# GNN and FFN layer on one core: where beta is added and in which order VectorE prepares the next tile

## The chip, the cores and the metric

The kernel runs on one core of a Trainium2 chip. The metric is the device time of one execution in microseconds. TensorE multiplies matrices, VectorE, ScalarE and GpSimd (POOL) do elementwise work, SyncE issues most of the DMAs.

## The reference

```python
x = x + gnn(layernorm(x)); x = x + ffn(layernorm(x))       # x: 1250 x 512, float32
# gnn, with h = layernorm(x):
msg   = h[dst] @ W_neigh.T + b_neigh                       # 20000 edges, dst sorted
neigh = segment_sum(msg, src) / max(degree(src), 1)
y     = h + relu(h @ W_self.T + b_self + neigh)
gnn   = (y - mean(y)) * rsqrt(var(y) + 1e-5) * gamma + beta
# ffn: router over 64 experts, top 2 with their probabilities as gates (capacity 512 each),
#      one shared pair of weights: gelu(x @ w1.T + b1) @ w2.T + b2, summed with the gates
```

## The kernel before

The 1250 nodes are ten tiles of 125 rows (TILES, counter t). Instead of gathering 20000 messages, the kernel makes one message per node (g = h times W_neigh) and a 1250 x 1250 matrix of edge counts, and multiplies the two. The time has two halves. This change lies in the first one, up to about 100 us, in which h, both weight products and the counts are made; then ten sums over neighbours and the feed-forward part follow.

**Work of the first half.** For each tile t, VectorE takes mean and variance of x (`stats_x(t)`: a bn_stats at L801 and a small aggregate at L802), GpSimd makes 1/sqrt(var + eps) of it (`inv_std`, L337 and L338), and VectorE writes h = (x - mean) * rstd (`norm_x(t)`, L795, out h_all). TensorE transposes h (`turn_h`, into PSUM tile p_T), ScalarE takes the float16 high half of the transposed tile and VectorE the low half (`turned_low_h(t)`, L798, out hT). TensorE then multiplies it by the neighbour weights (first product, L552 to L558, into p_G) and by the self weights (second product, into p_S), 13 matmuls of 512 columns each. ScalarE copies p_G to g_hi, and VectorE writes the rest g_lo (`message_low(t)`, L798). The counts come from one-hot matrices: VectorE compares keys with places (`one_hots(duo)`, two instructions at L884, a row part and a column part, in float16 from SBUF), TensorE multiplies the parts (L569, 4 duos or two "quads" are 16 matmuls), ScalarE copies the result and SyncE writes it to DRAM and loads it back as rows of the count matrix. The one-hots have six buffers. GpSimd also adds beta to x in place (`x_all`, L366, 125 x 512 float32), which is needed only in the second half, after h has been made of that tile. VectorE also splits three weights of the feed-forward part into halves (`split_lo`, L798, w_lo and wr_lo).

**Order.** Each engine has a list written out by hand, and semaphores join them. TensorE's loop over t (L626) is: first product of t, BEFORE[t] quads of counts, transpose of tile t + 1, second product of t, AFTER[t] quads. The first product of t waits for hT's low half of t and for g_lo of t - 1. VectorE's loop (L918) has for each t from 1: message_low(t), for t up to 2 turned_low_h(t + 1), norm_x(t + 2), for t over 2 turned_low_h(t + 1), then one-hots for BEFORE[t + 1] quads, stats_x(t + 3), a weight split in some rounds (w1 at t = 4, router at t = 5, w2 at t = 6), and one-hots for AFTER[t + 1] quads. Ahead of the loop stand norm_x(2), four duos of one-hots (for the first two quads) and stats_x(3). GpSimd's loop (L362) is inv_std(t + 3), then the addition of beta to tile t, after a wait on the arrival of beta and gamma (`affine_in`, L361). In-order engines mean that each addition stands behind the inv_std ahead of it, which waits for the statistics of a later tile.

```python
BEFORE = [0, 0, 1, 2, 1, 2, 1, 2, 2, 1]
AFTER = [0, 2, 2, 2, 2, 2, 2, 2, 2, 0]
```

Of the kernel before, what the change touches and what calls it, by code (L numbers as in the profile page):

```python
# [8 lines left out]
TILES = N_NODES // ROWS  # L9
PAIRS = TILES // 2  # L10
KC = DIM // 128
# [42 lines left out]
def gnn_ffn(nc, x, windows, dst_samples, src, dst, w_neigh_t, w_self_t, biases, gamma, beta,  # L54
# [10 lines left out]
    with ExitStack() as ctx:  # L65
        def sb(name, shape, dt=f32):
            return ctx.enter_context(nc.sbuf_tensor(name, shape, dt))
# [4 lines left out]
        def sem(name):  # L72
            return ctx.enter_context(nc.semaphore(name))
# [16 lines left out]
        w2_raw = sb("w2_raw", [128, FC, DIM])  # L90
# [4 lines left out]
        w2_hi, w2_lo = sb("w2_hi", [128, FC, DIM], f16), sb("w2_lo", [128, FC, DIM], f16)  # L95
# [37 lines left out]
        mv = sb("mv", [ROWS, 2, 2])  # L133
        rstd = sb("rstd", [ROWS, 2, 1])
        ve = sb("ve", [ROWS, 2, 1])
# [94 lines left out]
        var_done, rstd_done, h_done, xb_done = sem("var_done"), sem("rstd_done"), sem("h_done"), sem("xb_done")  # L230
# [86 lines left out]
        def _(pool):  # L317
            steps = [0]

            def chain(ins):  # L320

                steps[0] += 1
                ins.then_inc(pool_step, 1)
                pool.wait_ge(pool_step, steps[0])
# [10 lines left out]
            def inv_std(var_sem, rstd_sem, mean_var, v_e, r, t):  # L335
                pool.wait_ge(var_sem, t + 1)
                chain(pool.tensor_scalar(v_e[:, t % 2, :], mean_var[:, t % 2, 1:2], LN_EPS, None, ALU.add))  # L337
                pool.tensor_tensor(r[:, t % 2, :], v_e[:, t % 2, :], minus_half[:, 0:1], ALU.pow).then_inc(rstd_sem, 1)  # L338
# [20 lines left out]
            pool.iota(iota[:, :], [[1, N_NODES + 1]], base=0, channel_multiplier=0,  # L359
                      allow_small_or_imprecise_dtypes=True).then_inc(const_done, 1)  # L360
            pool.wait_ge(affine_in, 32)  # L361
            for t in range(TILES):  # L362
                if t + 3 < TILES:
                    inv_std(var_done, rstd_done, mv, ve, rstd, t + 3)
                pool.wait_ge(h_done, t + 1)
                pool.tensor_tensor(x_all[:, t, :], x_all[:, t, :], bet[:, :], ALU.add).then_inc(xb_done, 1)  # L366

            def inv_std_of_squares(sq_sem, rstd_sem, squares, v_e, r, i):
                pool.wait_ge(sq_sem, i + 1)
                chain(pool.tensor_scalar(v_e[:, i % 2, :], squares[:, i % 2, :], 1.0 / DIM, LN_EPS, ALU.mult, ALU.add))  # L370
                pool.tensor_tensor(r[:, i % 2, :], v_e[:, i % 2, :], minus_half[:, 0:1], ALU.pow).then_inc(rstd_sem, 1)  # L371
# [413 lines left out]
        def _(dve):  # L785
# [8 lines left out]
            def ts(o, i, s1, s2, op0, op1=None):  # L794
                return dve.tensor_scalar(o, i, s1, s2, op0) if op1 is None else dve.tensor_scalar(o, i, s1, s2, op0, op1)  # L795

            def stt(o, i0, s, i1, op0, op1):
                return dve.scalar_tensor_tensor(out=o, in0=i0, scalar=s, in1=i1, op0=op0, op1=op1)  # L798

            def statistics(src_ap, st, m, done):  # L800
                chain(dve.bn_stats(st, src_ap))  # L801
                dve.bn_aggr(m, st).then_inc(done, 1)  # L802

            def stats_x(t):
                dve.wait_ge(x_in[t], 16)
                if t >= 2:
                    dve.wait_ge(rstd_done, t - 1)
                    dve.wait_ge(h_done, t - 1)
                statistics(x_all[:, t, :], stats[:, t % 2, :], mv[:, t % 2, :], var_done)

            def norm_x(t):
                dve.wait_ge(var_done, t + 1)
                dve.wait_ge(rstd_done, t + 1)
                ts(h_all[:, t, :], x_all[:, t, :], mv[:, t % 2, 0:1], rstd[:, t % 2, :],
                   ALU.subtract, ALU.mult).then_inc(h_done, 1)

            def split_lo(raw, hi, lo, n):
                dve.wait_ge(w_hi_done, n + 1)
                stt(lo, raw, SW, hi, ALU.mult, ALU.subtract).then_inc(w_lo_done, 1)

            def turned_low_h(t):
                dve.wait_ge(hT_hi_done, t + 1)
                stt(hT_lo[:, t % 2, :, :].rearrange("p k n -> p (k n)"), p_T[:, 0:KC * ROWS], SH,
                    hT_hi[:, t % 2, :, :].rearrange("p k n -> p (k n)"), ALU.mult, ALU.subtract).then_inc(hT_lo_done, 1)
# [44 lines left out]
            def count_valid():  # L869

                ts(valid, first_row, 0.0, None, ALU.is_ge)
                d_ = p_R[:, WCHUNKS * GROUPS:2 * WCHUNKS * GROUPS].rearrange("p (c g) -> p g c", c=WCHUNKS)
                chain(stt(next_row, d_, float(PARTS), base_row[:, 1:GROUPS + 1, :], ALU.mult, ALU.subtract))
                dve.scalar_tensor_tensor(out=next_row, in0=next_row, scalar=0.0, in1=valid, op0=ALU.is_lt,
                                         op1=ALU.mult, accum_out=n_valid[:, :]).then_inc(n_valid_done, 1)
# [13 lines left out]
            def message_low(t):  # L889
                dve.wait_ge(g_hi_done, t + 1)  # L890
                stt(g_lo[:, t, :], p_G[0:ROWS, :], SG / (SH * SW), g_hi[:, t, :], ALU.mult, ALU.subtract).then_inc(g_lo_done, 1)
# [26 lines left out]
            for t in range(1, TILES):  # L918
                message_low(t)
                if t <= 2:  # L920
                    turned_low_h(t + 1)
                if t + 2 < TILES:
                    norm_x(t + 2)
                if 2 < t < TILES - 1:
                    turned_low_h(t + 1)
                if t == 1:
                    count_valid()
                if t + 1 < TILES:
                    for n in range(min(2 * BEFORE[t + 1], DUOS - duo)):
                        one_hots(duo)  # L930
                        duo += 1
                if t + 3 < TILES:
                    stats_x(t + 3)
                if t == 4:
                    split_lo(w1_raw[:], w1_hi[:], w1_lo[:], 2 * KC)
                if t == 5:
                    split_lo(wr_raw[:], wr_hi[:], wr_lo[:], 2 * KC + 1)
                if t == 3:
                    dve.wait_ge(missed_counted, 1)
                    ts(missed[:, :], p_P[0:1, 0:1], -1.0, float(N_EDGES), ALU.mult, ALU.add).then_inc(missed_done, 1)  # L940
                if t == 6:
                    split_lo(w2_raw[:], w2_hi[:], w2_lo[:], 2 * KC + 2)
                if t + 1 < TILES:
                    for _ in range(2 * AFTER[t + 1]):
                        one_hots(duo)
                        duo += 1
                if t >= TILES - 2:
                    for b in (range(1, 6) if t == TILES - 2 else range(6, SUMMED)):
                        sum_counts(b)
# [312 lines left out]
```

## Time and profile before

| | |
|---|---|
| median of 3 timed runs | 198.79 us (198.58 to 198.85) |
| profiled execution, its own time | 198.75 us |
| span from first to last instruction | 196.7 us |
| mean granted TensorE clock | 0.975 |
| TensorE busy | 182.4 us, 93% |
| VectorE busy | 160.2 us, 81% |
| ScalarE busy | 83.9 us, 43% |
| GpSimd busy | 48.1 us, 24% |

The span leaves out 2.05 us around the instructions of the profiled execution. Busy shares are means over the whole span; in the first half TensorE and VectorE are both busy nearly all the time. In a timeline, the durations of neighbouring instructions of one engine overlap a little, since the next one starts while the last one drains: what an instruction costs its engine is the distance from its start to the next start (its pitch), not its duration. The granted clock is 1.00 at 2.4 GHz and 0.50 at 1.2 GHz.

### The profile page before, as it was taken

How to read it: one execution, taken by the hardware profiler on the slowest of the kernel's cores; microseconds unless marked ns; L12 is line 12 of the kernel's file. 1: busy time of each engine (PE TensorE's matmuls, PEld its weight loads, DVE VectorE, ACT ScalarE, POOL GpSimd, SP SyncE). 2: the span in 40 equal slices, each digit the busy share in tenths (PEclk: the TensorE clock that was granted, in tenths of full speed). 3: DMA queues.
4: the chain of work that ended last, by engine and by line, in shares of the span. 5: the costliest groups of instructions: out<-in, count | busy, mean ns of one | idle time of the engine just before them, and what ended most of it. 6: DMA issues, size and time to landing. Idle time of an engine off the chain costs nothing.

```text
span 196.7 us, 3401 instructions
## 1 busy us (share of the span) xinstructions
PE 182.4 (93%) x1187; PEld 122.1 (62%) x1187; DVE 160.2 (81%) x428; ACT 83.9 (43%) x168; POOL 48.1 (24%) x88
## 2 busy tenths in 40 slices
PE   5999999898998999499999999899999999998980
PEld 3955665565665656247657666677676676674930
DVE  4589999999999999978723775797688589988882
ACT  3283353445543334305310344273277257478610
POOL 3380444042151409500000242211130311250000
PEclk9999999999999999759999999999999999999997
DMA  4936991435435525522530000000010110103033
GB/s 159 385 93 142 356 300 33 94 69 117 90 64 126 118 56 109 111 71 49 116 81 0 0 2 3 0 0 3 0 52 0 50 57 2 52 5 104 3 104 104
DMA packets 21564, 16.13 MB, mean 82 GB/s; under 512 B 15383, under 2 KB 16145, under 8 KB 21546
## 3 DMA queue, kind: packets, MB, share of 16 engines
q1 hardware_dynamic: 21414, 15.66, 30.1%
q0 software_dynamic: 96, 0.23, 0.4%
q8 instruction: 10, 0.16, 0.3%
q14 instruction: 8, 0.07, 0.1%
q10 hardware_dynamic: 36, 0.01, 0.0%
HBM read 10.02 MB, written 5.86 MB: 81 GB/s over the span
## 4 chain that ended last, share of the span: by engine, by line
DVE 42%; PE 40%; issue 6%; POOL 5%; ACT 4%; DVEq 1%; POOLq 0%; ACTq 0%
DVE hot_col L884 9%; DVE hot_row L884 9%; PE p_A L531 7%; PE p_G L674 3%; PE p_G L675 3%; DVE stats L801 3%; DVE hT L798 3%; DVE h_all L795 2%; PE p_R L531 2%; DVE g_lo L798 2%; PE p_S L674 2%; PE p_S L675 2%; POOL rstd L371 2%; PE p_D L531 2%; PE p_S L611 2%
## 5 line engine op out<-in xcount | busy, mean ns | idle before, releaser
L884 DVE TENSOR_TENSOR hot_row<-places,key_col 128x480 f16<-128x480 f16 x55 | 26.9, 489 | 1.9 <-PE p_A L569 1.9
L884 DVE TENSOR_TENSOR hot_col<-places,key_col 128x504 f16<-128x504 f16 x55 | 26.9, 490 | 0.0
L370 POOL TENSOR_SCALAR ve<-squares 125x1 f32<-125x1 f32 x20 | 5.2, 260 | 75.2 <-ACT wn_hi L461 56.9
L552 PE MATMUL p_G<-wn_hi,hT 128*125 128x512 f16 x40 | 16.8, 419 | 3.1 <-DVE hT L798 3.1
L674 PE MATMUL p_G<-g_hi,adj 125*125 125x512 f16 x50 | 19.1, 382 | 0.0
L674 PE MATMUL p_S<-g_hi,adj 125*125 125x512 f16 x50 | 19.0, 380 | 0.0
L675 PE MATMUL p_G<-g_lo,adj 125*125 125x512 f16 x50 | 19.0, 379 | 0.0
L675 PE MATMUL p_S<-g_lo,adj 125*125 125x512 f16 x50 | 19.0, 379 | 0.0
L569 PE MATMUL p_A<-hot_col,hot_row 128*120 128x125 f16 x220 | 16.5, 223 | 1.6 <-DVE hot_col L884 1.4
L569 PEld LDWEIGHTS p_A<-hot_col,hot_row 128*120 128x120 f16 x220 | 13.9, 133 | 5.6 <-issue 3.7
L428 ACT ACTIVATE g_hi<-p_G 125x512 f16<-125x512 f32 x10 | 6.0, 597 | 26.5 <-PE p_G L558 26.5
L461 ACT ACTIVATE wn_hi<-wn_raw,neg_mean 125x512 f32<-125x512 f32 x10 | 7.2, 720 | 22.4 <-DVE neg_mean L795 22.4
L337 POOL TENSOR_SCALAR ve<-mv 125x1 f32<-125x1 f32 x10 | 5.5, 553 | 44.7 <-DVE mv L802 44.7
L553 PE MATMUL p_G<-wn_lo,hT 128*125 128x512 f16 x40 | 16.4, 411 | 0.0
L554 PE MATMUL p_G<-wn_hi,hT 128*125 128x512 f16 x40 | 16.3, 408 | 0.0
L422 ACT ACTIVATE count_stage<-p_A 120x500 f16<-120x500 f32 (+1 forms) x28 | 15.0, 578 | 2.1 <-PE p_A L569 2.1
L435 ACT ACTIVATE s_all<-p_S 125x512 f32<-125x512 f32 x10 | 6.0, 597 | 23.3 <-PE p_S L558 23.3
L552 PE MATMUL p_S<-ws_hi,hT 128*125 128x512 f16 x40 | 15.2, 379 | 0.0
L554 PE MATMUL p_S<-ws_hi,hT 128*125 128x512 f16 x40 | 15.2, 379 | 0.0
L553 PE MATMUL p_S<-ws_lo,hT 128*125 128x512 f16 x40 | 15.2, 379 | 0.0
L366 POOL TENSOR_TENSOR x_all<-x_all,bet 125x512 f32<-125x512 f32 x10 | 13.6, 1366 | 2.1 <-DVE h_all L795 2.1
L1049 DVE SCALAR_TENSOR_TENSOR x_all<-ws_raw,rstd,x_all 125x512 f32<-125x512 f32 x10 | 7.5, 752 | 6.0 <-POOL rstd L371 6.0
(157 smaller groups left out, 426.0 us busy)
## 6 DMA issues: line engine op xcount, KB each, us to landing
counts<-count_stage SPq DMA_DIRECT2D x27, 117.2 KB, 3.8
adj<-counts SPq DMA_DIRECT2D x10, 312.5 KB, 3.7
x_all<-in_x SPq DMA_DIRECT2D x10, 256.0 KB, 7.1
result<-s_all SPq DMA_DIRECT2D x10, 224.0 KB
wn_raw<-in_w_neigh_t SPq DMA_DIRECT2D x4, 256.0 KB, 3.8
ws_raw<-in_w_self_t SPq DMA_DIRECT2D x4, 256.0 KB, 5.2
w_raw<-in_w_t SPq DMA_DIRECT2D x2, 512.0 KB, 7.9
result<-s_all SPq DMA_DIRECT2D x10, 26.0 KB
```

Of the source, the lines that this page charges most:

```text
L366: pool.tensor_tensor(x_all[:, t, :], x_all[:, t, :], bet[:, :], ALU.add).then_inc(xb_done, 1)
L422: act.activation(count_stage[:, m % STAGE_SLOTS, 0:cols], p_A[m % 2][0:HOT_ROWS, 0:cols], ACT.Copy)\
L531: ins = pe.matmul(bank_ap, a(k), b(k), start=(k == 0 and m == 0), stop=(k == n_chunks - 1 and m == len(pairs_) - 1 and bias_pair is None))
L552: pe.matmul(to, hT_hi[:, t % 2, k, :], w_hi[:, k, :], start=(k == 0), stop=False)
L553: pe.matmul(to, hT_hi[:, t % 2, k, :], w_lo[:, k, :], start=False, stop=False)
L554: pe.matmul(to, hT_lo[:, t % 2, k, :], w_hi[:, k, :], start=False, stop=False)
L569: ins = pe.matmul(p_A[m % 2][0:HOT_ROWS, PART * (g % 4):PART * (g % 4 + 1)], hot_row[:, duo % HOT_SLOTS, at, :], hot_col[:, duo % HOT_SLOT ...
L674: pe.matmul(p_N[i % 2][0:ROWS, :], adj[:, b, src_tile], g_hi[:, b, :], start=(b == 0), stop=False)
L675: ins = pe.matmul(p_N[i % 2][0:ROWS, :], adj[:, b, src_tile], g_lo[:, b, :], start=False, stop=(b == TILES - 1))
L798: return dve.scalar_tensor_tensor(out=o, in0=i0, scalar=s, in1=i1, op0=op0, op1=op1)
L884: ins = dve.tensor_tensor(hot[:, q, :, :].rearrange("p c (r t) -> p c r t", t=2), places[:, 0:n].rearrange("p (r t) -> p r t", t=2).unsque ...
L1049: dve.scalar_tensor_tensor(out=x_all[:, i, :], in0=centred[:, u, :], scalar=rstd1[:, u, :], in1=x_all[:, i, :], op0=ALU.mult, op1=ALU.add, ...
```

## The change

GpSimd adds beta to tiles 0, 1 and 2 before it makes the reciprocal deviation of tile 3; from then on it adds beta to tile t and then makes the reciprocal deviation of tile t + 1. Before, the addition to tile t stood behind that of tile t + 3. On VectorE, stats_x(t + 3) stands ahead of the one-hots of BEFORE[t + 1] instead of behind them, and the split of w2 moves from round 6, between the one-hots, to round 7 (TILES - 3), ahead of the one-hots. No instruction is added or dropped.

```diff
--- before.py
+++ after.py
@@ -359,11 +359,16 @@
             pool.iota(iota[:, :], [[1, N_NODES + 1]], base=0, channel_multiplier=0,
                       allow_small_or_imprecise_dtypes=True).then_inc(const_done, 1)
             pool.wait_ge(affine_in, 32)
-            for t in range(TILES):
-                if t + 3 < TILES:
-                    inv_std(var_done, rstd_done, mv, ve, rstd, t + 3)
+
+            def add_beta(t):
                 pool.wait_ge(h_done, t + 1)
                 pool.tensor_tensor(x_all[:, t, :], x_all[:, t, :], bet[:, :], ALU.add).then_inc(xb_done, 1)
+
+            add_beta(0)
+            for t in range(1, TILES):
+                add_beta(t)
+                if 2 <= t < TILES - 1:
+                    inv_std(var_done, rstd_done, mv, ve, rstd, t + 1)
 
             def inv_std_of_squares(sq_sem, rstd_sem, squares, v_e, r, i):
                 pool.wait_ge(sq_sem, i + 1)
@@ -923,14 +928,16 @@
                     norm_x(t + 2)
                 if 2 < t < TILES - 1:
                     turned_low_h(t + 1)
+                if t + 3 < TILES:
+                    stats_x(t + 3)
+                if t == TILES - 3:
+                    split_lo(w2_raw[:], w2_hi[:], w2_lo[:], 2 * KC + 2)
                 if t == 1:
                     count_valid()
                 if t + 1 < TILES:
                     for n in range(min(2 * BEFORE[t + 1], DUOS - duo)):
                         one_hots(duo)
                         duo += 1
-                if t + 3 < TILES:
-                    stats_x(t + 3)
                 if t == 4:
                     split_lo(w1_raw[:], w1_hi[:], w1_lo[:], 2 * KC)
                 if t == 5:
@@ -938,8 +945,6 @@
                 if t == 3:
                     dve.wait_ge(missed_counted, 1)
                     ts(missed[:, :], p_P[0:1, 0:1], -1.0, float(N_EDGES), ALU.mult, ALU.add).then_inc(missed_done, 1)
-                if t == 6:
-                    split_lo(w2_raw[:], w2_hi[:], w2_lo[:], 2 * KC + 2)
                 if t + 1 < TILES:
                     for _ in range(2 * AFTER[t + 1]):
                         one_hots(duo)
```

## Rows read from the trace of the kernel before

**Rows 1.** Chain of waits from 18 to 110 us, shares by line.

```profile
by line: DVE hot_col L884 19.1%; DVE hot_row L884 18.4%; issue 6.5%; DVE stats L801 5.3%; DVE hT L798 5.1%; DVE g_lo L798 4.8%; DVE h_all L795 4.6%; PE p_G L552 3.1%; PE p_G L553 2.8%; PE p_G L554 2.8%; PE p_A L569 2.7%; PE p_G L674 2.5%; D
```

**Rows 2.** VectorE's timeline: start us, us, engine, line, operation, out<-in, [idle before <-releaser].

```profile
32.67 1.48 DVE L884 TENSOR_TENSOR hot_row<-places,key_col 128x480 f16<-128x480 f16 x1
...
34.07 0.41 DVE L884 TENSOR_TENSOR hot_col<-places,key_col 128x504 f16<-128x504 f16 x1
```

**Rows 3.** GpSimd's timeline, same columns: the additions of beta.

```profile
32.50 1.38 POOL L366 TENSOR_TENSOR x_all<-x_all,bet 125x512 f32<-125x512 f32 x1
...
75.78 4.16 POOL L366 TENSOR_TENSOR x_all<-x_all,bet 125x512 f32<-125x512 f32 x3
...
82.00 1.26 POOL L366 TENSOR_TENSOR x_all<-x_all,bet 125x512 f32<-125x512 f32 x1 [2.06 <-DVE h_all L795]
```

**Rows 4.** VectorE's timeline: other instructions beside an addition.

```profile
27.03 1.42 DVE L795 TENSOR_SCALAR h_all<-x_all,mv,rstd 125x512 f32<-125x512 f32 x1
...
75.95 1.48 DVE L884 TENSOR_TENSOR hot_col<-places,key_col 128x504 f16<-128x504 f16 x1
...
81.39 0.53 DVE L795 TENSOR_SCALAR h_all<-x_all,mv,rstd 125x512 f32<-125x512 f32 x1
...
81.84 0.67 DVE L798 SCALAR_TENSOR_TENSOR hT<-p_T,hT 128x500 f16<-128x500 f32 x1
...
82.43 1.10 DVE L884 TENSOR_TENSOR hot_row<-places,key_col 128x480 f16<-128x480 f16 x1
```

**Rows 5.** Waits, TensorE on VectorE: us in total, times, longest.

```profile
PE p_G L552 <- DVE hT L798: 3.1, 4, 1.2
```

**Rows 6.** TensorE's timeline: counts and first matmuls of products.

```profile
26.05 1.12 PE L569 MATMUL p_A<-hot_col,hot_row 128*120 128x125 f16 x16
...
27.11 0.43 PE L552 MATMUL p_G<-wn_hi,hT 128*125 128x512 f16 x1
...
30.20 0.96 PE L569 MATMUL p_A<-hot_col,hot_row 128*120 128x125 f16 x8
...
78.33 0.67 PE L569 MATMUL p_A<-hot_col,hot_row 128*120 128x125 f16 x8
...
82.56 0.69 PE L552 MATMUL p_G<-wn_hi,hT 128*125 128x512 f16 x1 [1.21 <-DVE hT L798]
...
88.30 1.12 PE L569 MATMUL p_A<-hot_col,hot_row 128*120 128x125 f16 x16
```

**Rows 7.** Stretches: us, PE busy, PEld, DVE, ACT, POOL busy, PEclk, DMA share, GB/s.

```profile
81.00:82.00 1.00, 0.36 (x4) 0.22 (x4) 1.00 (x3) 0.59 (x1) 0.00 (x0) 0.62 0.67 165
...
82.00:88.00 6.00, 5.44 (x13) 2.72 (x13) 5.11 (x13) 0.00 (x0) 1.26 (x1) 0.50 0.32 76
```

**Rows 8.** VectorE's timeline from the first one-hot on.

```profile
22.39 0.40 DVE L884 TENSOR_TENSOR hot_row<-places,key_col 128x480 f16<-128x480 f16 x1
...
24.98 0.69 DVE L801 BATCH_NORM_STATS2 stats<-x_all 125x6 f32<-125x512 f32 x1
...
26.38 0.67 DVE L798 SCALAR_TENSOR_TENSOR hT<-p_T,hT 128x500 f16<-128x500 f32 x1
```

**Rows 9.** SyncE queue's timeline: the load of gamma.

```profile
14.68 0.43 SPq L281 DMA_DIRECT2D gam<-in_gamma  x1
```

**Rows 10.** DMA issues: KB, median us to landing.

```profile
gam<-in_gamma SPq DMA_DIRECT2D x1, 256.0 KB, 6.2
```

**Rows 11.** GpSimd's timeline: two iotas and one small instruction.

```profile
11.70 1.66 POOL L349 IOTA base_row<- 128x242 f32 x1
...
20.81 1.19 POOL L359 IOTA iota<- 128x1251 f16 x1
...
74.04 1.10 POOL L337 TENSOR_SCALAR ve<-mv 125x1 f32<-125x1 f32 x1 [6.73 <-DVE mv L802]
```

**Rows 12.** VectorE's timeline beside two of those.

```profile
12.84 0.69 DVE L801 BATCH_NORM_STATS2 stats<-x_all 125x6 f32<-125x512 f32 x1
...
73.87 1.19 DVE L798 SCALAR_TENSOR_TENSOR w_lo<-w_raw,w_hi 128x1024 f16<-128x1024 f32 x1
```

## The prediction

> **What bounds the kernel now.** I read the chain of waits first, over the first half only, because the change lies there. Half of it and more is VectorE, the one-hots alone 37.5% [rows 1]. So up to about 82 us VectorE sets the pace and TensorE follows. Next came VectorE's timeline, to see what a one-hot costs. Four duos, eight instructions, take 22.39 to 24.98, so 0.32 each and 1.30 per quad [rows 8]. But one at 32.67 holds its engine for 1.40, till 34.07 [rows 2]: 1.08 too long. GpSimd's timeline tells why: its addition of beta began at 32.50 [rows 3]. All ten additions do this. Eight hit a one-hot, the last three of the eight in a row at 75.95 to 80.1 (1.48 each, beside the 4.16 of three additions); addition 0 hits norm_x(3), 1.42 for 0.53; addition 9 hits a one-hot of 1.10 for 0.40 [rows 3, 4]. Sum: 8 x 1.08 + 0.89 + 0.70 = 10.2 us of VectorE.
>
> How much of it does TensorE feel? Its waits for hT's low half are 3.1 us in four, the longest 1.2 [rows 5]; 1.2 is the one ahead of tile 8, so three others make 1.9. Around that one the counts wait as well: from 78.33 (first of two quads) to the first product of tile 8 at 82.56 are 4.23 us, where the same work took 27.11 - 26.05 = 1.06 [rows 6], a wait of 3.17. One quad at 30.20 took 0.96 instead of 0.67: 0.29. And in that long wait the granted clock falls: 0.62 in 81 to 82, 0.50 from 82 to 88, the level of 1.2 GHz [rows 7]. The first product of tile 8 takes 88.30 - 82.56 = 5.74 instead of 30.20 - 27.11 = 3.09 [rows 6]: 2.65 lost. From 27.11 on TensorE therefore loses 1.9 + 0.29 + 3.17 + 2.65 = 8.0 us to the order of this half. That is all that the change can give back; behind it both engines run as before, later or earlier as a whole.
>
> **Tile 3 on: the additions get cover.** Addition t + 2 starts when norm_x(t + 2) ends. The last one of before is already placed so: norm_x(9) at 81.39, then turned_low_h at 81.84 beside the addition of 82.00, which takes its usual 0.67, and the one-hot of 82.43 is freed 0.70 late, at 83.13 [rows 3, 4]. An addition thus holds VectorE back until 1.29 after norm_x's pitch ends. New cover behind norm_x: turned_low_h 0.59 (81.84 to 82.43) and statistics with aggregate 0.82. The second figure is 24.98 to 26.38 = 1.40 with message_low in it [rows 8], less 0.58. 1.41 against 1.29: covered by 0.12, if the statistics don't wait too. In rounds 1 and 2 the low half stands ahead of norm_x, so only 0.82 covers and 0.47 is left, twice. In round 7 there are no statistics but the w2 split. A split of that size at 73.87 held GpSimd's small instruction of 74.04 for 1.10 [rows 11, 12], so the two exclude each other and the split waits up to 0.70.
>
> No row shows an addition beside statistics. Bounds: below, nothing; above, the whole 1.08 of a one-hot. The nearest row is the iota of 11.70, held until the statistics of 12.84 began and done at 13.36 inside their undisturbed 0.69 [rows 11, 12]; that is a writer only. I take nothing. The Trainium skill, "SBUF — State Buffer", section "Who interferes with whom", says that a VectorE instruction with at most one SBUF input outside the two-port modes never contends with GpSimd, while one with two SBUF inputs contends with a GpSimd instruction that reads SBUF. By it the statistics stay free and the split of w2 waits; if instead statistics behaved as norm_x does, five rounds would pay about 0.7 each on VectorE. The trace agrees as far as it goes: 0.67 for the low half from PSUM, 1.48 for the one-hot with two SBUF inputs.
>
> VectorE's sum: 3 x 1.08 (next part) + 2 x 0.47 + 0.70 = 4.9 instead of 10.2. Is it then still the bound? TensorE, waits taken off, does tiles 2 to 7 in (78.33 + 1.06 - 27.11) - 1.9 - 0.29 = 50.1, or 8.35 each [rows 5, 6]. VectorE per tile: 1.40 (statistics, message_low) + 0.45 (norm_x, 81.39 to 81.84) + 0.59 + 21 quads x 1.30 / 6 = 4.55, and 0.4 of splits (two of 1.19 over six tiles) [rows 4, 8, 12]: 7.4. With one addition of 1.08 it was 8.5, just above 8.35; now it is 7.4 to 7.9. TensorE becomes the bound and the waits of 1.9, 0.29 and 3.17 go, and with no wait the fall at 81 goes: 2.65. Late next is TensorE itself. Moving the w2 split costs nothing beside that: round 7's 1.19 + 0.70 is 1.9 in a round that had three stalls ahead of it, and VectorE leads there by the 0.9 per tile above, as far as the six buffers let it. The earlier statistics delay the first one-hots of each round by 0.82, under the same lead. GpSimd's reciprocal moves behind the addition, but norm_x that reads it comes a round later.
>
> **The start: three additions at once.** GpSimd used to stand at inv_std(3), which waited for statistics behind the four duos. Now it can add at once. Its iota ends at 22.0 [rows 11], the slower of the two loads landed about 14.68 + 6.2 = 20.9 [rows 9, 10], and norm_x(2) is over at 22.39, where the first one-hot starts [rows 8]. So additions 0, 1 and 2 run back to back against the first one-hots, as the three at 75.78 did: 3 x 1.08 = 3.24. Everything behind is late by that: turned_low_h(2), 26.38 before, starts at 29.62 and is through at 30.21. The first product of tile 2 follows 0.13 later (82.43 to 82.56), at 30.34 instead of 27.11: 3.2 lost, with nothing to hide it, since before TensorE came to it straight from the counts (26.05 + 1.06) [rows 4, 6, 8].
>
> In these 4.3 us (26.05 to 30.34) TensorE has only 1.06 of counts, so it idles 3.2. Before the fall of 81 it had idled alike: 3.17 of 4.23. Waits of the size of the other three (1.9 together) had no fall. I take the fall here too, with the same loss of 2.65 on the first product of tile 2; bounds are 0 (no fall) and, if the low clock lasts past this product, about 6 (below).
>
> **The sum.** - 8.0 + 3.2 + 2.65 = - 2.15 on the profiled execution's 198.75 (span 196.7 and 2.05 around it), which is 0.04 under the median of 198.79: 196.6.
>
> **Rivals.** 1. The early gap does not bring the clock down, since counts trickle into it as the duos finish. Then 8.0 - 3.2, less some 0.4 that the counts of tile 2 wait for a VectorE that is late and has had no pause of TensorE to catch up: 194.4. For it: the counts are spread over the gap. Against: so were those at 78 to 82.
>
> 2. Statistics and low halves are held as well, so that the additions cost 1.08 wherever they stand. The row at 81.84 speaks against it for the low half. VectorE would have its old 10 us of stalls, only earlier: ahead of turned_low_h(8) one addition more (1.08) and the w2 split less (1.19), so tile 8's product could start at 82.5. By TensorE's own path it starts at 82.56 - 5.36 (waits) + 3.23 + 2.65 = 83.1, later still. The time would be the forecast's, 196.6, so the cover decides nothing unless rival 1 holds too (then 82.5 and no loss of 2.65: 196.1).
>
> 3. Slower: the low clock outlasts the first product of tile 2. If it also covers the quad, the transpose and the second product, it costs 2 x 2.65 and 0.9 for what lies between: 6.2, and - 8.0 + 3.2 + 6.2 = + 1.4, 200.2. It turns slower than before where the low stretch costs more than 4.8, which is 9.6 us of work at half clock from 30.34. Against it: at 88 the clock was back at the end of one product [rows 6, 7].
>
> 4. The late fall stays, for instance because the counts of round 8 wait for the w2 split: + 2.65, 199.2, no change or a little slower.
>
> **How the numbers follow.** Forecast 62%, rival 1 18%, rival 2 7% (196.1 to 196.6), rival 3 8%, rival 4 5%. About 0.2%, 0.4 us, is what can be told from no change. Faster takes the first three: 0.85 (some taken off for what I have not seen); slower rival 3 and part of 4: 0.1; the rest 0.05. The range goes from rival 1 with a little more, 194.1, to the forecast with a low clock as long as the whole old one (about 6.6 us from 81.4 on, 3.3 lost) and some remaining stalls, 198.0; rivals 3 and 4 lie outside.
>
> **What would show it.** One-hots at 0.40 in rounds 3 to 7, with the additions beside turned_low_h and statistics of 0.69; if these grow to 1.4, rival 2. Three 1.48s from 22.4 on, the product of tile 2 at 30.3, a granted clock of 0.5 around 30 to 36: without it, rival 1. No waits of TensorE for hT in tiles 3 to 8, clock 1.00 around 80, and ScalarE's last copy of the half some 2 us earlier than before. The forecast is wrong if the additions don't bunch at 22 (beta and gamma late), or if TensorE's clock falls at any other place.

## The result and the profile after

The changed kernel takes 196.62 us in the median (195.04 to 200.21, twelve executions) beside 197.97 us (197.44 to 198.85) for the kernel before on the same chip. The ratio is 0.9894, 95% interval 0.9858 to 0.993: faster by 1.1%. Medians and ranges here and below are over all executions, while the ratios leave out the slow ones, here five of the twelve (199.39 us or more, at a mean granted clock of 0.966 to 0.978); the median of the other seven is 195.98 us. The profiled execution took 196.19 us against 198.75: 2.56 us less. All rows below are of such single executions.

The page of the changed kernel, its parts 1, 2 and 5 (lines below the change have moved: VectorE's by 5, so L889 is L884 of before):

```profile
span 194.2 us, 3401 instructions
...
PE 179.2 (92%) x1187; PEld 120.5 (62%) x1187; DVE 155.3 (80%) x428; ACT 83.9 (43%) x168; POOL 46.5 (24%) x88
...
PEclk9999999999999999999999999999999999999995
...
L889 DVE TENSOR_TENSOR hot_row<-places,key_col 128x480 f16<-128x480 f16 x55 | 23.3, 424 | 1.7 <-PE p_A L574 1.5
L889 DVE TENSOR_TENSOR hot_col<-places,key_col 128x504 f16<-128x504 f16 x55 | 23.6, 430 | 0.0
...
L679 PE MATMUL p_G<-g_hi,adj 125*125 125x512 f16 x50 | 19.1, 382 | 1.9 <-DMA adj<-counts 1.9
```

VectorE is busy 4.9 us less than before, TensorE 3.2 us less, most of it because its clock stays up in every slice but the last. The last line has something new: TensorE waits 1.9 us for a DMA, the load of a row block of counts.

GpSimd's timeline of the changed kernel (start us, us, engine, line, operation, [idle before <-releaser]). Three additions run back to back from 21.97 on, and a later one starts with the end of norm_x, at L800 now; rows of before: [rows 3].

```profile
21.97 4.06 POOL L365 TENSOR_TENSOR x_all<-x_all,bet 125x512 f32<-125x512 f32 x3
...
46.07 1.26 POOL L365 TENSOR_TENSOR x_all<-x_all,bet 125x512 f32<-125x512 f32 x1 [5.25 <-DVE h_all L800]
```

VectorE's timeline of the changed kernel, same columns, beside [rows 2, 4, 8] of the kernel before:

```profile
21.94 1.58 DVE L800 TENSOR_SCALAR h_all<-x_all,mv,rstd 125x512 f32<-125x512 f32 x1
23.44 1.47 DVE L889 TENSOR_TENSOR hot_row<-places,key_col 128x480 f16<-128x480 f16 x1
24.83 1.48 DVE L889 TENSOR_TENSOR hot_col<-places,key_col 128x504 f16<-128x504 f16 x1
...
46.50 0.67 DVE L806 BATCH_NORM_STATS2 stats<-x_all 125x6 f32<-125x512 f32 x1
...
47.31 0.38 DVE L889 TENSOR_TENSOR hot_row<-places,key_col 128x480 f16<-128x480 f16 x1
...
78.72 1.92 DVE L803 SCALAR_TENSOR_TENSOR w_lo<-w_raw,w_hi 128x1024 f16<-128x1024 f32 x1
```

The first addition holds norm_x(2) itself (1.58), the next two hold two one-hots. The statistics of 46.50 stand beside the addition of 46.07 to 47.33 and take their usual time; the one-hot behind them is free. The split of w2 takes 1.92 where a split of that size took 1.19 [rows 12].

TensorE's timeline of the changed kernel, beside [rows 6] of the kernel before:

```profile
23.58 0.65 PE L548 MATMUL p_T<-ident,h_all 125*128 125x125 f32 x4 [1.10 <-DVE h_all L800]
...
27.10 1.00 PE L574 MATMUL p_A<-hot_col,hot_row 128*120 128x125 f16 x12
28.31 0.44 PE L574 MATMUL p_A<-hot_col,hot_row 128*120 128x125 f16 x4 [0.21 <-DVE hot_col L889]
30.29 0.43 PE L557 MATMUL p_G<-wn_hi,hT 128*125 128x512 f16 x1 [1.54 <-DVE hT L803]
...
80.45 0.38 PE L557 MATMUL p_G<-wn_hi,hT 128*125 128x512 f16 x1
...
95.24 0.43 PE L679 MATMUL p_G<-g_hi,adj 125*125 125x512 f16 x1
...
101.25 0.43 PE L679 MATMUL p_G<-g_hi,adj 125*125 125x512 f16 x1 [1.91 <-DMA adj<-counts]
...
103.44 0.41 PE L679 MATMUL p_S<-g_hi,adj 125*125 125x512 f16 x1
```

Line by line: the first product of tile 2 starts at 30.29, that of tile 8 at 80.45 with no wait (82.56 before). The sums over neighbours begin at 95.24; in the kernel before, TensorE's timeline has them at 100.04, so 4.80 us are gained up to here. From the first product of tile 2 to the sums TensorE needs 95.24 - 30.29 = 64.95 where it needed 100.04 - 27.11 = 72.93: 7.98 us less. The second sum starts at 103.44 against 106.12: only 2.68 us are left. Between the two stands the wait of 1.91.

The granted clock of the changed kernel in stretches (us, PE busy, PEld, DVE, ACT, POOL, PEclk, DMA share, GB/s). It falls neither in the gap before 30.29 nor around 82, where it was 0.62 and 0.50 in the kernel before [rows 7]:

```profile
28.00:30.00 2.00, 0.54 (x6) 0.30 (x4) 1.97 (x5) 1.60 (x3) 0.75 (x2) 1.00 0.38 83
30.00:32.00 2.00, 1.71 (x8) 1.15 (x9) 1.97 (x5) 0.32 (x1) 1.27 (x2) 1.00 0.32 63
...
80.00:90.00 10.00, 10.00 (x79) 6.79 (x78) 9.93 (x24) 5.06 (x10) 0.00 (x0) 1.00 0.50 114
```

Where does the new wait come from? The chain of waits of the changed kernel (start us, us, what), ahead of the wait:

```profile
92.52 0.38 ACT count_stage L427
92.90 0.21 SPq L299
...
93.17 5.09 DMA counts<-count_stage
...
98.27 0.03 SPq L304
...
98.33 2.88 DMA adj<-counts
...
101.25 0.43 PE p_G L679
```

ScalarE's last copy of counts ends at 92.90, its write to DRAM takes 5.09 us to land, and only then may the load of the last row block start. For the kernel before, the view of DMA issues gives this last write, of 58.6 KB, 2.6 us. What differs is what is in flight beside it. SyncE's queue of the changed kernel:

```profile
85.99 3.57 SPq L299 DMA_DIRECT2D counts<-count_stage  x3
92.01 0.34 SPq L305 DMA_DIRECT2D adj<-counts  x1
92.79 0.85 SPq L299 DMA_DIRECT2D counts<-count_stage  x2
98.33 0.35 SPq L305 DMA_DIRECT2D adj<-counts  x1
```

SyncE works through its list in order. It stood at the load of tile 8's block from 89.6 until its counts had landed, issued it at 92.01, and right behind it the last two writes, at 92.79 and 92.9. So load and writes (312.5, 117.2 and 58.6 KB) run together, and the 16 DMA engines are busy to a share of 0.84 from 93.2 to 95.0. Before, the load of tile 8 went out at 94.48 and needed 3.7 us, the writes went out at 95.30 and 97.7, so the last one had only the end of that load beside it, and the load of tile 9 went out at 100.40. TensorE came 4.80 us earlier, the last load only 2.07, and there had been 0.7 us of slack (with the 2.88 us of this load it landed at about 103.3 before, and the matmul that reads it, at 103.98, did not wait): 4.80 - 2.07 - 0.7 = 2.0, close to the wait of 1.91. SyncE's own waits for landings of writes grew from 10.2 us in 8 to 18.5 us in 10. The Trainium skill, "DMA: Bandwidth & Descriptors", section "Issuing engines are not separate DMA queues", says that DMAs run on the same 16 DMA engines and interleave, whichever engine started them. The trace agrees: 5.09 us for the write with a load and another write beside it, 2.6 for it nearly alone.

### The profile page after: what moved, and what is told of

Same layout as the page of the kernel before. It is cut to its first block, busy times and chain, and to the rows that moved or that the text cites. A ratio compares the mean times of both kernels' runs of the same rounds, so it can differ in the third digit from the quotient of the medians.

```text
span 194.2 us, 3401 instructions
## 1 busy us (share of the span) xinstructions
PE 179.2 (92%) x1187; PEld 120.5 (62%) x1187; DVE 155.3 (80%) x428; ACT 83.9 (43%) x168; POOL 46.5 (24%) x88
## 4 chain that ended last, share of the span: by engine, by line
PE 66%; DVE 18%; DMA 4%; POOL 4%; issue 3%; ACT 2%; DVEq 1%; SPq 0%; POOLq 0%
PE p_A L536 9%; PE p_A L574 7%; PE p_S L680 3%; PE p_S L679 3%; PE p_G L557 3%; PE p_S L557 3%; PE p_S L558 3%; PE p_G L559 3%; PE p_S L559 3%; PE p_G L558 3%; PE p_R L536 3%; PE p_D L536 3%; DMA counts<-count_stage 3%; PE p_G L679 2%; PE p_G L680 2%
## 5 line engine op out<-in xcount | busy, mean ns | idle before, releaser
L889 DVE TENSOR_TENSOR hot_row<-places,key_col 128x480 f16<-128x480 f16 x55 | 23.3, 424 | 1.7 <-PE p_A L574 1.5
L889 DVE TENSOR_TENSOR hot_col<-places,key_col 128x504 f16<-128x504 f16 x55 | 23.6, 430 | 0.0
L365 POOL TENSOR_TENSOR x_all<-x_all,bet 125x512 f32<-125x512 f32 x10 | 12.9, 1301 | 34.3 <-DVE h_all L800 34.3
L557 PE MATMUL p_G<-wn_hi,hT 128*125 128x512 f16 x40 | 15.6, 389 | 1.5 <-DVE hT L803 1.5
L558 PE MATMUL p_G<-wn_lo,hT 128*125 128x512 f16 x40 | 15.3, 382 | 0.0
L559 PE MATMUL p_G<-wn_hi,hT 128*125 128x512 f16 x40 | 15.2, 379 | 0.0
L376 POOL TENSOR_TENSOR rstd<-ve,minus_half 125x1 f32<-125x1 f32 x20 | 12.6, 631 | 1.7
## 6 DMA issues: line engine op xcount, KB each, us to landing
counts<-count_stage SPq DMA_DIRECT2D x27, 117.2 KB, 3.9
adj<-counts SPq DMA_DIRECT2D x10, 312.5 KB, 3.5
```

Source lines behind the costliest of these rows:

```text
L557: pe.matmul(to, hT_hi[:, t % 2, k, :], w_hi[:, k, :], start=(k == 0), stop=False)
L558: pe.matmul(to, hT_hi[:, t % 2, k, :], w_lo[:, k, :], start=False, stop=False)
L559: pe.matmul(to, hT_lo[:, t % 2, k, :], w_hi[:, k, :], start=False, stop=False)
L889: ins = dve.tensor_tensor(hot[:, q, :, :].rearrange("p c (r t) -> p c r t", t=2), places[:, 0:n].rearrange("p (r t) -> p r t", t=2).unsque ...
```

## The experiments

The median of the kernel before was 197.8 to 197.9 us beside these variants; each interval is the 95% one of the ratio to it. In 13 of its 69 executions there it took 195.98 to 196.22 us at a mean granted clock of 0.989 to 0.997, in all others 197.44 or more. None of the 13 was traced; the clock suggests that the late fall of [rows 7] stays out in them, so its 2.65 us may not be there to be won in every execution. The diffs are shortened: `...` and words in place of code stand for what is left out.

**1. GpSimd's order alone** (in the kernel before).

```diff
-            for t in range(TILES):
-                if t + 3 < TILES:
-                    inv_std(..., t + 3)
-                add beta to tile t
+            add_beta(0)
+            for t in range(1, TILES):
+                add_beta(t)
+                if 2 <= t < TILES - 1:
+                    inv_std(..., t + 1)
```

> Only GpSimd's order of the change; VectorE keeps the order of before. Theory (TensorE is the bound from tile 2 on, as soon as the late group of three additions is gone): the additions behind tiles 3 to 7 find turned_low_h only as cover and still hold a one-hot by about 0.7 us each, VectorE pays some 8 to 9 us of stalls instead of 10.2, and yet the time is within 0.5 us of the changed kernel's, since TensorE's path (first product of tile 2 at about 30.3, then no long wait) decides. Rival (the cover by low half and statistics is what brings the gain): VectorE stays the bound and the time lies half way or nearer to the kernel before, 1 us or more above the changed kernel.

Measured: 200.84 us (197.46 to 203.11), ratio 1.0045 (0.999 to 1.0101). The theory put this variant within 0.5 us of the changed kernel, and missed: by the ratios it is 1.5% slower. The number is the rival's, but the rival's mechanism is not there, since behind 30.3 us no wait of TensorE for VectorE is left in its trace. Its granted clock in stretches, same columns as above:

```profile
30.00:32.00 2.00, 1.71 (x4) 0.98 (x5) 1.97 (x5) 0.32 (x1) 1.27 (x2) 0.50 0.31 63
...
104.00:106.00 2.00, 2.00 (x25) 1.80 (x25) 0.26 (x2) 0.00 (x0) 0.00 (x0) 0.70 0.00 0
...
108.00:110.00 2.00, 2.00 (x6) 1.08 (x5) 1.01 (x4) 0.82 (x2) 0.69 (x2) 0.50 0.00 0
```

TensorE's path up to the sums is nearly the changed kernel's: they begin at 95.96. But the wait for the last load is 2.94 us here, and then the clock falls to 0.50, from about 105 to 111. Here the early fall occurs too (0.50 in 30 to 32), which is why the sums begin 0.7 later than in the changed kernel. So the new wait has two prices: itself, and a low clock behind it.

**2. VectorE's order alone** (in the changed kernel, GpSimd's loop of before).

```diff
-            add_beta(0)
-            for t in range(1, TILES):
+            for t in range(TILES):
+                if t + 3 < TILES:
+                    inv_std(..., t + 3)
                 add_beta(t)
-                if 2 <= t < TILES - 1:
-                    inv_std(..., t + 1)
```

> Only VectorE's order of the change (statistics ahead of the one-hots, w2 split in round 7); GpSimd keeps the order of before. Theory: the additions still stand behind the reciprocal of tile t + 3, each holds a one-hot by 1.08, the three last ones still bunch around 75 us and TensorE still waits there; first product of tile 2 at 27.1. Time within 1 us of the kernel before. Rival (cover is what counts and the early statistics alone give it): 1.5 us or more faster than before.

Measured: 197.72 us (195.5 to 200.46), 0.9936 (0.9895 to 0.9977). TensorE waits 3.3 us in three for one-hots, the longest 1.2, and the clock is 0.66 in 75 to 80. The wait for the load is 0.5. The stalls stay while each addition stands behind a reciprocal of three tiles ahead.

**3. The first three additions go last** (in the changed kernel): beta is added to tiles 0 to 2 when both weight products of all tiles are done, at about 92 us, when VectorE has little left to do in this half.

```diff
-            add_beta(0)
-            for t in range(1, TILES):
-                add_beta(t)
-                if 2 <= t < TILES - 1:
+            for t in range(2, TILES):
+                if t > 2:
+                    add_beta(t)
+                if t < TILES - 1:
                     inv_std(..., t + 1)
+            pool.wait_ge(s_done, TILES)
+            for t in range(3):
+                add_beta(t)
```

> The changed kernel, but beta is added to tiles 0, 1 and 2 at the end of GpSimd's loop, behind ScalarE's last copy of p_S, where VectorE is idle (it waited 8.7 us for the degrees there). Theory: the 3.2 us lost at the start come back: first product of tile 2 at 27.1 instead of 30.3, end of the first half 3 us earlier, and no gap in which the clock could fall. If nothing else is late the time is 3 us below the changed kernel; the last load of counts, for which TensorE already waits 1.9 us, moves with TensorE's count and so does not eat it. Rival (the last load is bound by the DMA queue and not by TensorE's count): under 1.5 us of gain, and the wait for the load grows by what is gained before.

Measured: 197.95 us (196.94 to 199.07), 1.0017 (0.9981 to 1.0053). The sums begin at 92.13, so the 3.1 us of the three additions are truly gained, and all of it is lost again. SyncE's queue of this kernel and behind it, in a second fence, the clock in stretches:

```profile
91.16 0.34 SPq L305 DMA_DIRECT2D adj<-counts  x1
91.93 1.91 SPq L299 DMA_DIRECT2D counts<-count_stage  x2
96.82 0.35 SPq L305 DMA_DIRECT2D adj<-counts  x1
```

```profile
98.00:100.00 2.00, 0.34 (x2) 0.26 (x3) 0.00 (x0) 0.00 (x0) 0.00 (x0) 1.00 0.46 144
100.00:102.00 2.00, 2.00 (x20) 1.90 (x19) 0.00 (x0) 0.00 (x0) 0.00 (x0) 0.53 0.00 0
...
104.00:106.00 2.00, 2.00 (x6) 1.02 (x6) 1.67 (x5) 0.00 (x0) 0.00 (x0) 0.50 0.00 0
```

The last load leaves at 96.82, only 1.5 us earlier than in the changed kernel (98.33) for engines that are 3.1 earlier. TensorE waits 3.4 us and goes on at half clock. DMA writes of counts are 67.3% of the chain of waits between 84 and 106. This is what the rival named: the queue of writes and loads is the bound here. In the changed kernel that chain still goes back to a copy of ScalarE at 92.52; here it is writes and loads that wait for one another from 73.8 us on.

**4. The early gap filled** (in the changed kernel): matmuls of ones into an unused bank stand where TensorE idles before 30.29. This was to show whether an early clock fall makes the executions near 200 us.

```diff
+                if t == 1:
+                    keep_warm(4, p_D)      # ahead of turn_h(2)
...
+                if t == 1:
+                    keep_warm(6, p_D)      # behind the counts of round 1
```

> The changed kernel with 10 matmuls of ones on TensorE (into p_D, unused then) in the two gaps around 22.5 and 28.8 us, ahead of the transpose of tile 2 (4) and ahead of the first product of tile 2 (6). Theory (the gap at 26 to 30 sometimes brings the clock to 1.2 GHz and sometimes not, and this makes the spread of 195.0 to 200.2 over the executions): all executions lie between 195 and 197, none near 200, the lowest unchanged. Rival (the spread comes from the late part, or from DMA): the spread stays, with executions near 200.

Measured: 200.88 us (200.17 to 201.5), 1.0139 (1.01 to 1.0179); a miss. The gap is filled, the sums begin at 95.24 as in the changed kernel, yet all six executions are near 201. The wait for the last load is 3.3 us in the profiled one, and the clock is at 0.50 from 102 to 110. So it is not the early gap that makes this time; it is the place found in the first and third experiment. The last load goes out at 99.75, 1.4 us later than in the changed kernel, although ScalarE's last copy starts at 92.52 in both. The chain of waits of this kernel tells how:

```profile
81.31 5.42 DMA counts<-count_stage
...
87.67 5.78 DMA counts<-count_stage
...
94.69 4.99 DMA counts<-count_stage
...
99.75 2.86 DMA adj<-counts
```

Behind a copy of ScalarE at 80.68 it is three writes in a row, the second and third held up in SyncE's list by a load that waited for the one before. The load of tile 7 already goes out 1.2 us later than in the changed kernel (86.81 against 85.59), that of tile 8 1.5 later (93.53 against 92.01). Experiments 1 and 8 have the same pattern, three writes in a row from 81.7 and four from 77.6. What makes the queue late there in the first place stays open.

**5. First additions last, loads of counts later.** SyncE issues the load of a tile's block only two quads after the counts that it needs, so it has seldom to wait for their landing and the last writes aren't queued behind a load.

```diff
-                while tile < TILES and (4 * m >= PER_TILE * (tile + 1) or m == QUADS - 1):
+                while tile < TILES and (4 * m >= PER_TILE * (tile + 1) + 8 or m == QUADS - 1):
```

with GpSimd's order of experiment 3.

> Additions of beta to tiles 0 to 2 last (as in the run before), and SyncE issues the load of a tile of counts two quads later, so that it does not stand waiting for a write to land while the next write is ready; the loads of tiles 8 and 9 come behind the last write. Theory (the gain of the first half is eaten by SyncE's in-order queue: in the run with the first additions last the sums began at 92.1 but the last load came at 99.7, and in the wait of 3.4 the clock fell): the last write goes out at about 90.2 and lands in 2.6, the load of tile 9 goes out at about 93 and lands near 96, when TensorE reaches it; wait under 0.6, clock 1.00 there; 191 to 192.5 us. Rival (the DMA engines themselves are the limit, each write and load is slower when they are packed): the last load lands at 98.5 or later, wait over 2, time 195 or more.

Measured: **190.98 us** (190.76 to 191.08), 0.9653 (0.96 to 0.9706). SyncE's queue of this kernel:

```profile
86.18 4.00 SPq L299 DMA_DIRECT2D counts<-count_stage  x3
90.69 2.38 SPq L305 DMA_DIRECT2D adj<-counts  x2
```

The last writes go out as soon as ScalarE has made them, the last one lands in 2.8 us, and both loads follow. TensorE's waits for loads are gone, the clock is 1.00 from 90 to 104, and SyncE waits 3.7 us for landings of writes, where it waited 22.1 in experiment 3 and 18.8 in the changed kernel (18.5 at L304 and 0.3 at L305). The step from experiment 3 is 7 us, from one condition.

**6. The changed kernel with loads later.**

```diff
-                ... 4 * m >= PER_TILE * (tile + 1) or ...
+                ... 4 * m >= PER_TILE * (tile + 1) + 8 or ...
```

> The changed kernel with SyncE's loads two quads later and nothing else. Theory: the wait of 1.9 us for the last load goes, and with it the executions near 200 us, whose clock falls in this wait: 193.5 to 195, narrow. Rival (DMA engines the limit): as the changed kernel, with its spread.

Measured: 194.10 us (193.84 to 195.38), 0.9821 (0.9763 to 0.9878), and no execution near 200 among six. With the load wait taken away none is left, in a small number of executions. The two at 195.2 and 195.4 remain; the profiled execution is one of them. Its granted clock in stretches:

```profile
30.00:32.00 2.00, 1.71 (x6) 1.06 (x7) 1.97 (x5) 0.32 (x1) 1.27 (x2) 0.77 0.31 64
32.00:34.00 2.00, 2.00 (x6) 1.01 (x5) 1.97 (x8) 0.00 (x0) 0.82 (x3) 0.50 0.01 4
34.00:36.00 2.00, 2.00 (x16) 1.18 (x15) 2.00 (x7) 0.82 (x2) 0.00 (x0) 0.88 0.00 0
```

So the fall that I had forecast in the early gap exists, but not in every trace. Its price: the last matmul of the product of tile 2 is at 34.71 here and at 33.03 in the changed kernel, 1.68 later, of which the transpose behind it (35.57 against 34.53) has 1.04 left.

**7. The kernel before with loads later.**

```diff
-                ... 4 * m >= PER_TILE * (tile + 1) or ...
+                ... 4 * m >= PER_TILE * (tile + 1) + 8 or ...
```

> The kernel before with SyncE's loads two quads later. Theory: TensorE had no wait for a load there (the slow clock of tile 8 gave the queue 2.65 us), so nothing is gained: within 0.5 us of before. Rival (the queue held the kernel before as well, unseen): 1 us or more faster.

Measured: 197.87 us (197.55 to 199.0), 1.0039 (0.9998 to 1.0081). Nothing is gained: before the change the loads were not on the path, in keeping with the slack of 0.7 us above.

**8. The wait for the last load filled** (in the changed kernel): nine matmuls of ones ahead of it.

```diff
+                        if b == TILES - 1:
+                            keep_warm(9, p_D)
                         pe.wait_ge(counts_in[b], 16)
```

> The changed kernel with 9 matmuls of ones on TensorE into p_D, 1.9 us of work, ahead of the sums' wait for the last load of counts. Theory (the executions near 200 are those in which this wait is about 3 us and the clock then falls for some 6 us, which costs about 3): the wait stays but the clock does not fall, so all executions lie between 194.5 and 198. Rival (the slow executions are slow for another reason): executions near 200 stay.

Measured: 198.57 us (196.62 to 201.42), 1.0032 (0.9987 to 1.0077); a miss. The granted clock of the profiled execution (201.42 us, its slowest) in stretches:

```profile
102.00:104.00 2.00, 0.38 (x3) 0.23 (x3) 0.00 (x0) 0.00 (x0) 0.00 (x0) 1.00 0.40 143
104.00:106.00 2.00, 2.00 (x25) 1.92 (x24) 0.00 (x0) 0.00 (x0) 0.00 (x0) 0.71 0.00 0
106.00:108.00 2.00, 2.00 (x12) 1.51 (x12) 0.71 (x4) 0.00 (x0) 0.00 (x0) 0.50 0.00 0
```

The load landed at 103.7, 2.5 us later than in the changed kernel; the clock also fell in the early gap of this execution (0.50 in 30 to 32). 1.6 us of wait were left behind the nine matmuls, and the clock fell all the same, though TensorE was idle for less than the 1.9 us there. So filling the wait has not been shown to hold the clock; what is shown is that taking the wait away does.

**9. As 5, but VectorE in its order of before.**

```diff
-                if t + 3 < TILES:
-                    stats_x(t + 3)
-                if t == TILES - 3:
-                    split_lo(w2_raw...)
                 ... one-hots of BEFORE[t + 1]
+                if t + 3 < TILES:
+                    stats_x(t + 3)
...
+                if t == 6:
+                    split_lo(w2_raw...)
```

> The fastest so far (additions to tiles 0 to 2 last, SyncE's loads two quads later, 191.0 us) with VectorE's part of the change undone: statistics behind the one-hots, w2 split in round 6. Theory (TensorE is the bound once no additions bunch): the additions to tiles 3 to 9 hold a one-hot by about 0.7 to 1.1 each, some 3.5 us more of VectorE, nearly all under TensorE: 191.0 to 191.8. Rival (the cover is needed to keep VectorE ahead): 192.5 or more, with waits of TensorE for one-hots or for hT.

Measured: **190.49 us** (190.35 to 190.74), 0.9627 (0.9586 to 0.9667), the fastest of all. VectorE's timeline of it:

```profile
42.76 0.66 DVE L806 SCALAR_TENSOR_TENSOR hT<-p_T,hT 128x500 f16<-128x500 f32 x1
43.34 1.10 DVE L892 TENSOR_TENSOR hot_row<-places,key_col 128x480 f16<-128x480 f16 x1
```

A one-hot of 1.10 us stands in five rounds, since without the statistics in between the low half covers an addition only in part, as in [rows 4]. It costs nothing: from 18 to 110 us TensorE waits for no engine. VectorE's part of the change covers an addition well, but once the additions stand at norm_x, VectorE is not the bound and the cover buys nothing; it even makes the first one-hots of each round later, and experiment 5 has a wait of 0.33 us for one at 30.64.

**10. As 2, with loads later.**

```diff
-                ... 4 * m >= PER_TILE * (tile + 1) or ...
+                ... 4 * m >= PER_TILE * (tile + 1) + 8 or ...
```

> VectorE's part of the change with GpSimd's order of before, and SyncE's loads two quads later. In the run with VectorE's part alone times went from 195.5 to 200.5, with a fall of the clock around 77. Theory (the three additions that bunch around 73 us decide, so GpSimd's part brings the gain): 196 to 198.5, slower than the changed kernel with later loads (194.1), the wait for one-hots around 75 stays. Rival (the early statistics bring it): 194.5 or less.

Measured: 196.92 us (195.48 to 198.27), 0.9931 (0.9891 to 0.997). The waits for one-hots are 3.3 us as in experiment 2, and the clock is 0.65 and 0.67 in 75 to 80 and 80 to 85. The traced execution (198.27 us) is the slowest of the twelve. With the loads out of the way in both, GpSimd's order is worth 196.92 - 194.10 = 2.8 us in the medians and 195.48 - 193.84 = 1.6 in the lowest executions, in which the mean granted clock is 0.994 to 0.996.

**11. As 4, with loads later.**

```diff
+ keep_warm(4, p_D) and keep_warm(6, p_D) as in 4
-                ... 4 * m >= PER_TILE * (tile + 1) or ...
+                ... 4 * m >= PER_TILE * (tile + 1) + 8 or ...
```

> The changed kernel with SyncE's loads two quads later and the 10 matmuls of ones in the two early gaps. Theory: the upper ones of the executions without the filling (195.2 and 195.4 against 193.8) are those in which the clock fell at about 31 in the gap; with the gap filled none has it, so all lie between 193.6 and 194.2. Rival (their cause lies elsewhere): executions above 195 stay.

Measured: 194.06 us (193.94 to 194.36), 0.9807 (0.9765 to 0.9848). The executions at 195.2 and 195.4 of experiment 6 are gone and the clock is 1.00 from 28 to 36. An estimate from this, with six executions each: the early fall costs about 1.3 us where it occurs, and filling the gap prevents it at a price of 0.1 to 0.2 us.

**12. As 5, with additions of one column.** An addition then holds VectorE for next to nothing; beta is left out of the other 511 columns, so the result is not the layer's.

```diff
-                pool.tensor_tensor(x_all[:, t, :], x_all[:, t, :], bet[:, :], ALU.add)
+                pool.tensor_tensor(x_all[:, t, 0:1], x_all[:, t, 0:1], bet[:, 0:1], ALU.add)
```

> The fastest so far with each addition of beta cut to one column of 512, so beta is left out of the other 511: what the additions still cost there. Theory (in that order they are covered or under TensorE, at most 0.5 remains from the half-covered ones of rounds 1 and 2): 190.5 to 191.1. Rival (the port lock still costs VectorE where it matters): 189.5 or less.

Measured: 190.61 us (190.42 to 190.97), 0.963 (0.9589 to 0.9671). The additions of experiment 5 still cost at most 0.4 us, and experiment 9, with whole additions, is as fast as this one; there is nothing more to have from them.

## Why the time came out where the prediction put it, and the steps that did not

The forecast of 196.6 us for this kernel matches the median of the twelve, and its - 2.15 is near the - 2.56 of the profiled executions. Both are luck in part. The sum is near because one term that was wrong stood in for one that was missing. And it started from 198.75 us, while the median of the kernel before over twelve executions is 197.97, so the medians differ by 1.35 only. By its steps:

- **- 8.0 for the waits and the late fall: held.** The waits for hT in tiles 3 to 8 are gone, the first product of tile 8 starts at 80.45, the clock is 1.00 from 80 to 90. It measures 7.98. Up to the sums, - 8.0 + 3.2 = - 4.8 was forecast without a fall in the early gap, and 100.04 to 95.24 is - 4.80. Experiments 2 and 10 show that it needs GpSimd's order; the trace of experiment 1 and the time of experiment 9 that it doesn't need VectorE's.
- **+ 3.2 for three additions at once: held,** 30.29 for 30.34. But the first one hits norm_x(2) (21.94, 1.58 us) and not the first one-hot, because it starts 0.03 after norm_x(2) did. I had it start behind norm_x(2), but an addition to tile 0 waits only for h of tile 0. So the transpose behind norm_x(2) is late as well, and TensorE's idle time falls into 1.10, 0.21 and 1.54 us with work in between. Experiment 3 takes the additions away from there and its sums begin 3.1 earlier: the term measured by itself.
- **+ 2.65 for a clock fall in that gap: failed.** In the profiled execution there is none (1.00 in 28 to 34). Where it occurs, in the traces of experiments 1, 6 and 8, it makes the product 1.3 to 1.7 us longer and not 2.65, of which 0.7 to 1.0 is left at the next transpose, and about 1.3 in the time (6 against 11). The rival without it, 194.4, had this right, and it is what the kernel takes as soon as the loads are out of the way: 194.1 in experiment 6.
- **Cover by the low half and the statistics: held, but it buys no time** (9 against 5). VectorE is busy 4.9 us less, where 10.2 - 4.9 = 5.3 was forecast. Statistics of 0.67 beside an addition, one-hot free behind them, w2's split + 0.73 (forecast 0.70), the half-covered one-hot at 39.17 takes 0.88, so + 0.48 (forecast 0.47). The rival in which statistics are held is out. The Trainium skill, "SBUF — State Buffer", section "Who interferes with whom", says that a VectorE instruction with at most one SBUF input, outside the two-port modes, does not contend with GpSimd, and that one with two contends with a GpSimd instruction that reads SBUF. The trace agrees: 0.67 us for the statistics, 1.92 for the split of w2.
- **"Behind it both engines run as before, later or earlier as a whole": failed.** This is the sentence that misses a term. I treated the counts' way through DRAM as if it moved along. It does not: SyncE's queue waits for landings, and when TensorE and ScalarE run ahead, writes pile up behind a waiting load and beside it. It takes 1.91 us in the profiled execution, and about 0.2 more is lost up to the second sum: - 4.80 becomes - 2.68 there and - 2.56 at the end. Experiments 6 and 7 show the term by itself: with the loads later the changed kernel loses it and the kernel before, which had 0.7 us of slack, gains nothing.
- **The slower rival** (a low clock that lasts, + 1.4, 200.2) names the wrong place, but a long low clock does occur and the time is nearly right: where the load wait grows to about 3 us, in experiments 1, 3 and 4, and in the profiled execution of 8 with matmuls of ones in the wait, the clock is at half for 6 to 9 us behind it. That the changed kernel's own executions of 199.4 to 200.2 are the same thing is an inference: none of them was traced. For it speak that they are gone without the load wait (6 and 11, twelve executions) and that their mean clock is lower.

What stays open is why SyncE's queue is late from some 74 to 82 us on in the traces of experiments 1, 3, 4 and 8, with load waits of about 3 us, and why it still waits for ScalarE in that of the changed kernel, with 1.9.

## What to carry to other kernels

When a change lets engines run ahead, follow the data that leaves them to its next reader through every in-order queue, and compute the slack there (here 0.7 us) before you write "later or earlier as a whole"; a view of waits of the DMA-issuing queue shows it. A load that must wait for earlier writes belongs far enough behind them in the queue that it doesn't wait, or it takes the writes behind it along: one condition in SyncE's loop was worth nothing before this change, about 1.9 us after it (195.98 to 194.10) and 7 us with the first additions moved. Work that locks another engine out costs only while that engine is the bound: put it in that engine's idle time (here at 92 us), and then check whether a reordering made to hide it is still needed (190.49 us without it, 190.98 with it).

## What the runs showed of the hardware that was not expected

- The same write of 58.6 KB landed in 2.6 us in the kernel before and 2.8 in experiment 5, and in 5.1 us in the changed kernel, right behind a load of 312.5 KB and a write of 117.2 KB.
- An addition on GpSimd that started 0.03 us after a norm_x on VectorE held it for a whole addition (1.58 us for 0.53), while one that started with the following statistics left them at 0.67.
- TensorE's clock is not a function of the schedule alone: the same gap before 30.29 (1.10, 0.21 and 1.54 us idle) left it at 1.00 in the changed kernel and took it to 0.50 in experiment 1, with the same starts of instructions within 0.01 us from 22.05 up to 30.29; in experiment 6, with only 0.52 us idle in place of the 1.10, it fell as well. A wait of 1.6 us (experiment 8) was followed by a fall, one of 1.9 (the changed kernel) not.
